# Layer folds moved to the first units, and two kinds of small VectorE work given to GpSimd, in a five-layer gated graph network

## The chip, the cores and the metric

The kernel runs on one core of a Trainium2 chip. The metric is the device time of one execution in microseconds (us); the runs' median is compared. Engines: TensorE (PE in rows; PEld is its weight load), VectorE (DVE), ScalarE (ACT), GpSimd (POOL) and SyncE (SP), which here issues DMAs.

## The reference, cut to what matters

64 graphs of 128 nodes with 128 features. Layer norm and relu, then five layers of a gated graph network with shared gate weights, then a masked residual:

```python
h = jnp.maximum(_layernorm(x, axis=-1), 0.0)
A = (adj != 0).astype(x.dtype)
for l in range(5):
    m = jnp.einsum('bnd,de->bne', h, weight[l])
    agg = jnp.einsum('bij,bid->bjd', A, m)
    h = _gru_cell(agg, h, w_ih, w_hh, b_ih, b_hh)
out = x + h * mask[..., None]
```

`_gru_cell` computes r and z as sigmoids of gi + gh, n = tanh(i_n + r * h_n), and (1 - z) * n + z * h.

## The kernel before, in words

The graphs are cut into 16 tiles of 4 graphs (512 columns). A unit is one layer of one tile; there are 80, and the tiles go in four groups of four: units 0 to 3 are layer 0 of tiles 0 to 3, units 4 to 7 their layer 1, and so on to unit 19; unit 20 is layer 0 of tile 4. Each engine has one instruction stream, written out by hand as a loop over units K with semaphores between engines.

The layer's weight is multiplied into the gate weights once, V_l = weight[l] x w_ih^T (a *fold*: one float32 product of 384 columns on TensorE into the bank `ps_f`, `fold(l)`, L370). ScalarE scales it to a float16 part `v_hi` (`v_high`, L482) and VectorE writes the rest as `v_lo` (`v_low`, L665). Every later product is three float16 products (high x high, high x low, low x high).

In unit K, TensorE does the nine products with h into `ps_r`, `ps_z`, `ps_hn`; the six products with s = A^T h into `ps_r` and `ps_z`, for which it waits for `s_lo` of VectorE; the aggregation of the next unit into `ps_s`, 16 products of 128 columns (as much as two wide ones); and three products into `ps_in[K % 2]`. ScalarE does `gate_r`, `gate_z`, `s_high` of the next unit, the high part of the previous unit's state (`state_high`) and `gate_n`. VectorE does `r_times_hn` (rhn, L608), `n_input` (L614), `s_low` of the next unit (L602), then side work, then `new_state`: a step that multiplies n by z - 1 (L620) and the subtraction that gives h (L625). GpSimd does zh = z * h (`kept`, L789), the low part of the previous state (`state_low`, L794, into hp), then its own side work. SyncE transposes states by DMA.

The side work prepares tiles 4 to 15, spread over ten units (stages 0 to 9) each; the first unit is 4, 7, 10, 13 for tiles 4 to 7, then 18, 23, and so on every five. Stage 0: `moments` (VectorE). Stage 1: `aggregate` and `opposite_mean` (minus_mean, L586; VectorE), `inverse_std` (GpSimd). Stages 3 and 4: normalization in halves (ScalarE). Stage 5: its high part (ScalarE) and low part (GpSimd, L777, into nat). Stage 6: `split` (ScalarE) and two DMA transposes. Stage 7: `adjacency`, the comparison with zero (VectorE, L593). Stages 8 and 9: `join`, in halves, a copy of 16-bit halves `halves_t` into the state (VectorE, L660). So tile 4's second join is in unit 13, tile 5's in units 15 and 16. Tiles 0 to 3 are prepared ahead of and in units 0 to 2, where TensorE also transposes or waits for `hp` by DMA.

The folds before: layer 0's in `first`, layer 1's in unit 0, those of layers 2, 3, 4 at the ends of units 6, 10, 14; the v parts of layer 1 are made in unit 2 and the others in the fold's own unit. While it waits in `first`, TensorE does filler products on zeros (`awake`).

Of the kernel before, what the change touches and what calls it, by code (L numbers as in the profile page):

```python
# [5 lines left out]
ALU = mybir.AluOpType  # L6
# [7 lines left out]
P = 128  # L14
TG = 4
# [21 lines left out]
def gnn_kernel(nc, x, xT, adj, mask_row, fold_lhs, w_ihT, w_hhT, bias_ih, bias_hh, ident, out):  # L37
# [44 lines left out]
    with ExitStack() as ctx:  # L82
        def sb(name, shape, dt=F32):
            return ctx.enter_context(nc.sbuf_tensor(name, shape, dt))
# [4 lines left out]
        def sem(name):  # L89
            return ctx.enter_context(nc.semaphore(name))  # L90
# [32 lines left out]
        var_eps = sb("var_eps", [P, 2, TG])  # L123
        eps = sb("eps", [P, TG])
        neg_half = sb("neg_half", [P, TG])
        rstd = sb("rstd", [P, 2, TG])
        minus_mean = sb("minus_mean", [P, 2, TG])
        shift = sb("shift", [P, 2, TG])
# [34 lines left out]
        bias_done, u_hi_done, u_lo_done = sem("bias_done"), sem("u_hi_done"), sem("u_lo_done")  # L163
        v_mm, v_hi_done, v_lo_done = sem("v_mm"), sem("v_hi_done"), sem("v_lo_done")

        bn_done, aggr_done, minus_done = sem("bn_done"), sem("aggr_done"), sem("minus_done")
        var_done, rstd_done = sem("var_done"), sem("rstd_done")
        shift_done, h0_done, a_done, t_mm = sem("shift_done"), sem("h0_done"), sem("a_done"), sem("t_mm")
        nat_hi_init, nat_lo_init = sem("nat_hi_init"), sem("nat_lo_init")
# [26 lines left out]
        def pair(buffer, t):  # L196
            return buffer[:, t % RING].rearrange("p g c -> p (g c)")

        def folding(K):

            return (K + 2) // FIRST if K % FIRST == FIRST - 2 and K < LAST * FIRST else 0

        block = ctx.enter_context(nc.Block())

# [77 lines left out]
        def _(pe):  # L282
# [85 lines left out]
                last.then_inc(t_mm, 1)  # L368

            def fold(l):  # L370
                if l:
                    pe.wait_ge(v_lo_done, l)
                nc.tensor.matmul(ps_f[:, 0:CG], block_of(fold_in, l), wih_sb[:], start=True, stop=True).then_inc(v_mm, 1)

            def awake(count):

# [3 lines left out]
            def first():  # L380
                pe.wait_ge(blank_set, 1)
                awake(16)
                pe.wait_ge(wih_loaded, 16)
                pe.wait_ge(fold_loaded, 16)
                fold(0)
                bound()
                pe.wait_ge(ident_loaded, 16)
                transpose_first(0)
                awake(4)

            def bound():
                pe.wait_ge(consts_set, 3)
# [4 lines left out]
            for K in range(N):  # L397
                if K:
                    h_products(K)
                else:  # L400
                    first_h_products()
                if K == N - 1:
                    break
                if K == 0:
                    fold(1)
                pe.wait_ge(s_lo_done, K + 1)
                if K < L * FIRST and K % FIRST == 0:
                    pe.wait_ge(v_lo_done, units[K][1] + 1)
                s_product(K, 0, ps_r).then_inc(r_mm, 1)
                s_product(K, 1, ps_z).then_inc(z_mm, 1)  # L410
                if K + 1 < FIRST:
                    transpose_first(K + 1)
                aggregate(K + 1)
                if K >= 2:
                    pe.wait_ge(h_done, K - 1)
                s_product(K, 2, ps_in[K % 2]).then_inc(in_mm, 1)
                if folding(K) > 1:
                    fold(folding(K))

        @block.scalar  # L420
        def _(act):
# [59 lines left out]

            def v_high(l):  # L482
                act.wait_ge(v_mm, l + 1)
                nc.scalar.activation(v_hi[:, l], ps_f[:, 0:CG], ACT.Copy, scale=scale[:, 0:1]).then_inc(v_hi_done, 1)

            def move_mask():

# [39 lines left out]
            for K in range(N):  # L527
                if K < N - 1:
                    gate_r(K)
                    if K == 0:  # L530
                        natural_high(2)
                    if K == 1:
                        gate_n(0)
                    gate_z(K)
                    s_high(K + 1)
                else:
                    gate_z(K)
                    gate_r(K)
                    move_mask()
                if K == 1:  # L540
                    natural_high(3)
                if K > 1 and units[K - 1][1] < LAST:
                    state_high(K - 1)
                if K == 0:
                    layernorm(3, 0)
                    layernorm(3, 1)
                else:
                    gate_n(K)
                if folding(K):
                    v_high(folding(K))  # L550
                if K < FIRST - 1:
                    transposed(K + 1)
                if K == 1:
                    state_high(0)
                if K in tile_at_stage[3]:
                    layernorm(tile_at_stage[3][K], 0)
                if K in tile_at_stage[4]:
                    layernorm(tile_at_stage[4][K], 1)
                if K in tile_at_stage[5]:
                    natural_high(tile_at_stage[5][K])  # L560
                if K in tile_at_stage[6]:
                    split(tile_at_stage[6][K])
# [3 lines left out]
        def _(dve):  # L566
# [97 lines left out]

            def v_low(l):  # L665
                dve.wait_ge(v_hi_done, l + 1)
                nc.vector.scalar_tensor_tensor(out=v_lo[:, l], in0=ps_f[:, 0:CG], scalar=scale[:, 0:1], in1=v_hi[:, l],
                                               op0=ALU.mult, op1=ALU.subtract).then_inc(v_lo_done, 1)

            def weight_bound():  # L670
# [60 lines left out]
            for K in range(N):  # L731
                r_times_hn(K)
                if K == 0:
                    opposite_mean(3)
                n_input(K)
                if K + 1 < N:
                    s_low(K + 1)
                if K == 0:
                    adjacency(3)
                if K in tile_at_stage[0]:  # L740
                    moments(tile_at_stage[0][K])
                if K in tile_at_stage[1]:
                    aggregate(tile_at_stage[1][K])
                    opposite_mean(tile_at_stage[1][K])
                if K in tile_at_stage[7]:
                    adjacency(tile_at_stage[7][K])
                for half in range(2):
                    if K in tile_at_stage[8 + half]:
                        join(tile_at_stage[8 + half][K], half)
                if K == 1:  # L750
                    new_state(0)
                if 0 < K < N - 1:
                    new_state(K)
                elif K:
                    masked_open(K)
                    last_result(K)
                if END <= K < N - 1:
                    masked_state(K)
                if folding(K):
                    v_low(folding(K))  # L760

        @block.gpsimd
        def _(pool):
            def inverse_std(t):
                pool.wait_ge(aggr_done, t + 1)
                if t >= 2:
                    pool.wait_ge(h0_done, 2 * (t - 1))
                nc.gpsimd.tensor_tensor(var_eps[:, t % 2], mean_var[:, t % 2, :, 1], eps[:], ALU.add).then_inc(var_done, 1)
                pool.wait_ge(var_done, t + 1)
                nc.gpsimd.tensor_tensor(rstd[:, t % 2], var_eps[:, t % 2], neg_half[:], ALU.pow).then_inc(rstd_done, 1)  # L770
                pool.wait_ge(minus_done, t + 1)
                pool.wait_ge(rstd_done, t + 1)
                nc.gpsimd.tensor_tensor(shift[:, t % 2], minus_mean[:, t % 2], rstd[:, t % 2], ALU.mult).then_inc(shift_done, 1)

            def natural_low(t):
                pool.wait_ge(nat_hi_init, t + 1)
# [45 lines left out]
            def first():  # L822
                nc.gpsimd.memset(eps[:], EPS).then_inc(consts_set, 1)
                nc.gpsimd.memset(neg_half[:], -0.5).then_inc(consts_set, 1)
                nc.gpsimd.memset(ones[:], 1.0).then_inc(consts_set, 1)
                pool.wait_ge(consts_set, 2)
                inverse_std(0)
                inverse_std(1)
                natural_low(0)
                inverse_std(2)  # L830
                natural_low(1)
                inverse_std(3)
                natural_low(2)

            first()
            for K in range(N):
                kept(K)
                if K == N - 1:
                    kept_result(K)
                    final(TILES - 2)  # L840
                if K == 0:
                    natural_low(3)
                if K and units[K - 1][1] < LAST:
                    state_low(K - 1)
                if K in tile_at_stage[1]:
                    inverse_std(tile_at_stage[1][K])
                if K in tile_at_stage[5]:
                    natural_low(tile_at_stage[5][K])
                if K == N - FINISH:
                    masked_last_h()  # L850
                if K in ending and ending[K] < starts[-1]:
                    masked_result(ending[K])
                if K in adding:
                    final(adding[K])
# [36 lines left out]
```

## Time and profile before

| | |
|---|---|
| median of 3 runs | 372.87 us (372.85 to 373.84) |
| profiled execution, its own time | 372.54 us |
| its span in the trace | 370.5 us |
| TensorE, VectorE, ScalarE, GpSimd busy | 97%, 88%, 81%, 68% of the span |
| granted TensorE clock, mean | 0.997 of full speed |

The profile is of one execution. Starts in its timeline are microseconds from the start of the span. "Busy" of TensorE includes overlap between products in its pipeline, so the distance between starts says more than the duration of one.

### The profile page before, as it was taken

The page shows a single profiled execution, that of the slowest core. Times are in us where ns is not written, and L with a number is a line of the kernel's source. Part 1 is how long each engine was busy: PE and PEld are TensorE (multiplying, and loading weights), DVE is VectorE, ACT ScalarE, POOL GpSimd, SP SyncE. Part 2 cuts the span into 40 slices and gives each one's busy share as a digit, 9 for nine tenths or more (in the row PEclk, how much of TensorE's full clock was granted, in tenths as well). Part 3 has the DMA queues.
Part 4 walks back from the last instruction along what each step waited for, and adds up shares of the span by engine and source line. Part 5 has one row for each costly group of instructions (what it writes and reads, how often), then busy time and mean ns, then how long its engine had stood idle before and what let it go on. Part 6 is the DMA issues. An engine that isn't in the chain of part 4 may idle for free.

```text
span 370.5 us, 6533 instructions
## 1 busy us (share of the span) xinstructions
PE 360.6 (97%) x2128; PEld 181.8 (49%) x2128; DVE 327.0 (88%) x604; ACT 299.7 (81%) x495; POOL 253.7 (68%) x244
## 2 busy tenths in 40 slices
PE   8999999999999999999999999999999999999992
PEld 3455555454455555555555555555545455555541
DVE  4967988999999999999999999999998987787886
ACT  5987788998869988898877889899877777777753
POOL 3765758668357878788655878878656777755574
PEclk9999999999999999999999999999999999999998
DMA  7634434849661693948624385765834543349522
GB/s 254 200 58 86 115 75 98 170 108 169 151 108 36 153 186 64 217 96 184 156 59 105 69 182 101 154 132 155 145 98 114 121 109 58 85 100 235 121 57 85
DMA packets 108512, 46.03 MB, mean 124 GB/s; under 512 B 97728, under 2 KB 98112, under 8 KB 108480
## 3 DMA queue, kind: packets, MB, share of 16 engines
q1 hardware_dynamic: 108336, 45.37, 55.0%
q8 instruction: 17, 0.28, 0.4%
q10 hardware_dynamic: 144, 0.26, 0.2%
q14 instruction: 15, 0.12, 0.1%
HBM read 17.57 MB, written 4.19 MB: 59 GB/s over the span
## 4 chain that ended last, share of the span: by engine, by line
PE 80%; DVE 9%; ACT 4%; issue 3%; DMA 2%; POOL 1%; SPq 0%; DVEq 0%; ACTq 0%; POOLq 0%
PE ps_r L284 8%; PE ps_z L285 8%; PE ps_z L286 8%; PE ps_z L284 8%; PE ps_r L286 8%; PE ps_r L285 8%; PE ps_s L358 4%; PE ps_s L357 4%; PE ps_in L286 4%; PE ps_in L285 4%; PE ps_in L284 4%; PE ps_hn L286 4%; PE ps_hn L284 4%; PE ps_hn L285 4%; DVE ps_in L614 2%
## 5 line engine op out<-in xcount | busy, mean ns | idle before, releaser
L789 POOL TENSOR_TENSOR zh<-z,h 128x512 f32<-128x512 f32 x80 | 101.9, 1274 | 90.4 <-ACT z L470 90.3
L464 ACT ACTIVATE r<-ps_r,b_sum,unscale 128x512 f32<-128x512 f32 x80 | 62.2, 778 | 38.1 <-PE ps_r L286 37.7
L474 ACT ACTIVATE ps_in<-ps_in,b_ih,unscale 128x512 f32<-128x512 f32 x80 | 60.0, 751 | 23.3 <-DVE ps_in L614 22.0
L794 POOL TENSOR_TENSOR hp<-h,hp 128x512 f16<-128x512 f32 x64 | 74.0, 1156 | 0.0
L608 DVE SCALAR_TENSOR_TENSOR rhn<-ps_hn,b_hn,r 128x512 f32<-128x512 f32 x80 | 59.8, 747 | 10.3 <-ACT r L464 10.1
L614 DVE TENSOR_TENSOR ps_in<-ps_in,rhn 128x512 f32<-128x512 f32 x80 | 56.0, 700 | 10.8 <-PE ps_in L286 5.0
L470 ACT ACTIVATE z<-ps_z,b_sum,unscale 128x512 f32<-128x512 f32 x80 | 61.6, 770 | 0.7 <-PE ps_z L286 0.7
L625 DVE TENSOR_TENSOR h<-zh,ps_in 128x512 f32<-128x512 f32 x76 | 52.3, 688 | 8.0 <-POOL zh L789 0.2
L620 DVE SCALAR_TENSOR_TENSOR ps_in<-z,ps_in 128x512 f32<-128x512 f32 x79 | 54.5, 690 | 5.0 <-ACT ps_in L474 5.0
L602 DVE TENSOR_TENSOR s_lo<-ps_s,s_hi 128x512 f16<-128x512 f32 x80 | 54.5, 681 | 0.1
L458 ACT CAST s_hi<-ps_s 128x512 f16<-128x512 f32 x80 | 46.6, 582 | 0.0
L357 PE MATMUL ps_s<-a,nat 128*128 128x128 f16 x320 | 44.3, 219 | 0.0
L358 PE MATMUL ps_s<-a,nat 128*128 128x128 f16 x320 | 44.3, 219 | 0.0
L480 ACT CAST hp<-h 128x512 f16<-128x512 f32 x64 | 40.7, 636 | 0.6 <-DVE h L625 0.6
L357 PEld LDWEIGHTS ps_s<-a,nat 128*128 128x128 f16 x320 | 31.3, 98 | 9.5 <-POOL nat L777 0.5
L358 PEld LDWEIGHTS ps_s<-a,nat 128*128 128x128 f16 x320 | 31.3, 98 | 9.0
L284 PE MATMUL ps_r<-hp,u_hi 128*128 128x512 f16 x79 | 30.0, 379 | 1.2 <-DMA hp<-nat 1.2
L284 PE MATMUL ps_r<-s_hi,v_hi 128*128 128x512 f16 x80 | 30.4, 380 | 0.5 <-DVE s_lo L602 0.4
L284 PE MATMUL ps_z<-s_hi,v_hi 128*128 128x512 f16 x80 | 30.3, 379 | 0.5 <-DVE s_lo L602 0.5
L285 PE MATMUL ps_r<-s_lo,v_hi 128*128 128x512 f16 x80 | 30.3, 379 | 0.0
L286 PE MATMUL ps_r<-s_hi,v_lo 128*128 128x512 f16 x80 | 30.3, 379 | 0.0
L285 PE MATMUL ps_z<-s_lo,v_hi 128*128 128x512 f16 x80 | 30.3, 379 | 0.0
(108 smaller groups left out, 742.2 us busy)
## 6 DMA issues: line engine op xcount, KB each, us to landing
x_in<-in_x SPq DMA_DIRECT2D x16, 256.0 KB, 4.1
adj_in<-in_adj SPq DMA_DIRECT2D x16, 256.0 KB, 3.3
x_out<-in_xT SPq DMA_DIRECT2D x16, 256.0 KB, 3.0
mask_in<-in_mask_row SPq DMA_DIRECT2D x16, 256.0 KB, 3.7
out<-x_out SPq DMA_DIRECT2D x15, 256.0 KB, 3.2
nat<-hp SPq DMA_TRANSPOSE x64, 3.1
fold_in<-in_fold_lhs SPq DMA_DIRECT2D x1, 320.0 KB, 3.6
out<-x_out ACTq DMA_DIRECT2D x1, 256.0 KB, 2.1
```

The source lines that it names most:

```text
L284: nc.tensor.matmul(ps[:], w_hi, m_hi, start=start, stop=False)
L285: nc.tensor.matmul(ps[:], w_hi, m_lo, start=False, stop=False)
L286: return nc.tensor.matmul(ps[:], w_lo, m_hi, start=False, stop=stop)
L357: nc.tensor.matmul(block_of(ps_s, q), block_of(nat_hi(t), q), a_q, start=True, stop=False)
L358: last = nc.tensor.matmul(block_of(ps_s, q), block_of(nat_lo(t), q), a_q, start=False, stop=True)
L464: nc.scalar.activation(r[:], ps_r[:], ACT.Sigmoid, bias=b_sum[:, 0:1], scale=unscale[:, 0:1]).then_inc(r_done, 1)
L470: nc.scalar.activation(z[:, K % 2], ps_z[:], ACT.Sigmoid, bias=b_sum[:, 1:2], scale=unscale[:, 0:1]).then_inc(z_done, 1)
L474: nc.scalar.activation(ps_in[K % 2][:], ps_in[K % 2][:], ACT.Tanh, bias=b_ih[:, 2:3], scale=unscale[:, 0:1]).then_inc(n_done, 1)
L608: nc.vector.scalar_tensor_tensor(out=rhn[:], in0=ps_hn[:], scalar=b_hn[:, 0:1], in1=r[:], op0=ALU.add, op1=ALU.mult).then_inc(rhn_done, 1)
L614: nc.vector.tensor_tensor(ps_in[K % 2][:], ps_in[K % 2][:], rhn[:], ALU.add).then_inc(npre_done, 1)
L789: nc.gpsimd.tensor_tensor(zh[:, K % 2], z[:, K % 2], h[:, t % RING], ALU.mult).then_inc(zh_done, 1)
L794: nc.gpsimd.tensor_tensor(h_lo(t), h[:, t % RING], h_hi(t), ALU.subtract).then_inc(h_lo_done, 1)
```

## The change

Layer 1's fold moves into `first`, into the bank `ps_in[1]`, in place of three of four filler products; layer 2's into unit 0; layer 3's to the end of unit 2; layer 4's to unit 10. The v parts of layers 1 and 2 are made in units 0 and 1, those of 3 and 4 in units 6 and 10. TensorE waits in unit 1, ahead of its products into `ps_in[1]`, until `v_lo` of layer 1 has been made from that bank. The adjacency comparison of tiles 4 to 7 goes from VectorE at stage 7 to GpSimd at stage 6 (units 10, 13, 16, 19), last in GpSimd's unit, in the form (x == 0) == 0. Minus the mean of tiles 4 to 15 goes from VectorE to GpSimd, between the power and the product in `inverse_std`, by a product with a constant -1, which GpSimd sets ahead of unit 0.

```diff
+        def pool_compares(t):
+            return FIRST <= t < starts[2]
         def folding(K):
-            return (K + 2) // FIRST if K % FIRST == FIRST - 2 and K < LAST * FIRST else 0
+            return (K + 2) // FIRST + 1 if K % FIRST == FIRST - 2 and FIRST < K < (LAST - 1) * FIRST else 0
+        def folded(l):
+            return ps_in[1] if l == 1 else ps_f
...
             def fold(l):
-                if l:
-                    pe.wait_ge(v_lo_done, l)
-                nc.tensor.matmul(ps_f[:, 0:CG], block_of(fold_in, l), wih_sb[:], start=True, stop=True).then_inc(v_mm, 1)
+                if l > 1:
+                    pe.wait_ge(v_lo_done, 1 if l == 2 else l)
+                nc.tensor.matmul(folded(l)[:, 0:CG], block_of(fold_in, l), wih_sb[:], start=True, stop=True).then_inc(v_mm, 1)
...
                 transpose_first(0)
-                awake(4)
+                fold(1)
+                awake(1)
...
                 if K == 0:
-                    fold(1)
+                    fold(2)
...
                 aggregate(K + 1)
+                if K == 1:
+                    pe.wait_ge(v_lo_done, 2)
                 if K >= 2:
                     pe.wait_ge(h_done, K - 1)
                 s_product(K, 2, ps_in[K % 2]).then_inc(in_mm, 1)
-                if folding(K) > 1:
+                if K == FIRST - 2:
+                    fold(3)
+                if folding(K) > 3:
                     fold(folding(K))
...
                 if K < FIRST - 1:
                     transposed(K + 1)
+                if K < 2:
+                    v_high(K + 1)
                 if K == 1:
                     state_high(0)
...
                     aggregate(tile_at_stage[1][K])
-                    opposite_mean(tile_at_stage[1][K])
-                if K in tile_at_stage[7]:
+                if K in tile_at_stage[7] and not pool_compares(tile_at_stage[7][K]):
                     adjacency(tile_at_stage[7][K])
...
+                if K == 0:
+                    v_low(1)
                 if K == 1:
                     new_state(0)
+                    v_low(2)
...
-                pool.wait_ge(minus_done, t + 1)
+                if t >= FIRST:
+                    nc.gpsimd.tensor_tensor(minus_mean[:, t % 2], mean_var[:, t % 2, :, 0], neg_one[:], ALU.mult).then_inc(
+                        minus_done_pool, 1)
+                    pool.wait_ge(minus_done_pool, t - FIRST + 1)
+                else:
+                    pool.wait_ge(minus_done, t + 1)
...
+            def adjacency(t):
+                pool.wait_ge(adj_loaded[t % ADJ], 16 * (t // ADJ + 1))
+                nc.gpsimd.tensor_scalar(a[:, t % RING], adj_in[:, t % ADJ], 0.0, 0.0, ALU.is_equal, ALU.is_equal).then_inc(a_done, 1)
...
                 natural_low(2)
+                nc.gpsimd.memset(neg_one[:], -1.0).then_inc(neg_one_set, 1)
+                pool.wait_ge(neg_one_set, 1)
...
                     natural_low(tile_at_stage[5][K])
+                if K in tile_at_stage[6] and pool_compares(tile_at_stage[6][K]):
+                    adjacency(tile_at_stage[6][K])
```

## Rows read from the trace of the kernel before

**Rows 1.** The page, part 1: engine, busy us, share, instructions; weight loads are PEld.

```profile
PE 360.6 (97%) x2128; PEld 181.8 (49%) x2128; DVE 327.0 (88%) x604; ACT 299.7 (81%) x495; POOL 253.7 (68%) x244
```

**Rows 2.** Chain that ended last, end of unit 6: start us, us, what.

```profile
44.94 0.65 PE ps_f L373 x2
45.59 0.22 PE ps_r L284
```

**Rows 3.** TensorE's timeline, units 13 and 16: start us, us, engine line op.

```profile
73.79 0.38 PE L286 MATMUL ps_hn<-hp,u_lo 128*128 128x512 f16 x1
74.30 0.39 PE L284 MATMUL ps_r<-s_hi,v_hi 128*128 128x512 f16 x1
...
87.73 0.38 PE L286 MATMUL ps_hn<-hp,u_lo 128*128 128x512 f16 x1
88.48 0.39 PE L284 MATMUL ps_r<-s_hi,v_hi 128*128 128x512 f16 x1 [0.37 <-DVE s_lo L602]
```

**Rows 4.** TensorE's timeline in front and at the end of unit 2.

```profile
8.97 1.03 PE L378 MATMUL ps_in<-blank 128*128 128x512 f16 x4
...
26.48 0.38 PE L286 MATMUL ps_in<-s_hi,v_lo 128*128 128x512 f16 x1
27.44 0.39 PE L284 MATMUL ps_r<-hp,u_hi 128*128 128x512 f16 x1 [0.58 <-DMA hp<-nat]
```

**Rows 5.** ScalarE's timeline, units 0 to 2; idle time and its end in brackets.

```profile
19.95 0.78 ACT L464 ACTIVATE r<-ps_r,b_sum,unscale 128x512 f32<-128x512 f32 x1 [0.59 <-PE ps_r L286]
...
24.84 0.62 ACT L480 CAST hp<-h 128x512 f16<-128x512 f32 x1 [0.62 <-DVE h L625]
...
28.44 0.57 ACT L484 ACTIVATE v_hi<-ps_f,scale 128x384 f16<-128x384 f32 x1
```

**Rows 6.** VectorE's timeline, units 1 and 2.

```profile
20.77 0.75 DVE L608 SCALAR_TENSOR_TENSOR rhn<-ps_hn,b_hn,r 128x512 f32<-128x512 f32 x1 [2.18 <-ACT r L464]
...
27.64 0.68 DVE L602 TENSOR_TENSOR s_lo<-ps_s,s_hi 128x512 f16<-128x512 f32 x1
...
29.95 0.61 DVE L667 SCALAR_TENSOR_TENSOR v_lo<-ps_f,scale,v_hi 128x384 f16<-128x384 f32 x1
```

**Rows 7.** Timelines of VectorE and ScalarE, units 11 and 12.

```profile
69.81 0.66 DVE L586 TENSOR_SCALAR minus_mean<-mean_var 128x4 f32<-128x4 f32 x1
...
70.71 0.68 DVE L620 SCALAR_TENSOR_TENSOR ps_in<-z,ps_in 128x512 f32<-128x512 f32 x1
...
72.10 0.75 DVE L608 SCALAR_TENSOR_TENSOR rhn<-ps_hn,b_hn,r 128x512 f32<-128x512 f32 x1
...
70.52 0.78 ACT L464 ACTIVATE r<-ps_r,b_sum,unscale 128x512 f32<-128x512 f32 x1
```

**Rows 8.** Timelines of ScalarE, VectorE and GpSimd, unit 10.

```profile
61.21 0.78 ACT L464 ACTIVATE r<-ps_r,b_sum,unscale 128x512 f32<-128x512 f32 x1 [0.54 <-PE ps_r L286]
...
63.56 0.68 DVE L602 TENSOR_TENSOR s_lo<-ps_s,s_hi 128x512 f16<-128x512 f32 x1
64.16 0.86 DVE L572 BATCH_NORM_STATS2 bn<-x_in 128x6 f32<-128x128 f32 x4
...
63.96 1.15 POOL L794 TENSOR_TENSOR hp<-h,hp 128x512 f16<-128x512 f32 x1
```

**Rows 9.** Timelines of VectorE and GpSimd, units 13 and 21.

```profile
79.06 0.45 DVE L660 COPY h<-halves_t 128x512 uint16<-128x512 uint16 x1
...
114.01 1.28 DVE L660 COPY h<-halves_t 128x512 uint16<-128x512 uint16 x1
...
114.92 1.46 POOL L800 TENSOR_TENSOR mask_in<-mask_in,h 128x512 f32<-128x512 f32 x1
```

**Rows 10.** Groups of GpSimd instructions: count, busy us, mean ns, idle before, releaser.

```profile
L789 POOL TENSOR_TENSOR zh<-z,h 128x512 f32<-128x512 f32 x80 | 101.9, 1274 | 90.4 <-ACT z L470 90.3
...
L825 POOL MEMSET ones<- 128x128 f32 x1 | 0.2, 204 | 0.0
...
L823 POOL MEMSET eps<- 128x4 f32 x1 | 0.1, 101 | 0.3 <-POOLq L862 0.3
```

More of the change, by code:

```diff
@@ L125, in gnn_kernel @@
         neg_half = sb("neg_half", [P, TG])
+        neg_one = sb("neg_one", [P, TG])
         rstd = sb("rstd", [P, 2, TG])
@@ L164, in gnn_kernel @@
         v_mm, v_hi_done, v_lo_done = sem("v_mm"), sem("v_hi_done"), sem("v_lo_done")
-        bn_done, aggr_done, minus_done = sem("bn_done"), sem("aggr_done"), sem("minus_done")
+        bn_done, aggr_done, minus_done, minus_done_pool, neg_one_set = sem("bn_done"), sem("aggr_done"), sem("minus_done"), sem("minus_done_pool"), sem("neg_one_set")
         var_done, rstd_done = sem("var_done"), sem("rstd_done")
@@ L483, in v_high @@
                 act.wait_ge(v_mm, l + 1)
-                nc.scalar.activation(v_hi[:, l], ps_f[:, 0:CG], ACT.Copy, scale=scale[:, 0:1]).then_inc(v_hi_done, 1)
+                nc.scalar.activation(v_hi[:, l], folded(l)[:, 0:CG], ACT.Copy, scale=scale[:, 0:1]).then_inc(v_hi_done, 1)
             def move_mask():
@@ L666, in v_low @@
                 dve.wait_ge(v_hi_done, l + 1)
-                nc.vector.scalar_tensor_tensor(out=v_lo[:, l], in0=ps_f[:, 0:CG], scalar=scale[:, 0:1], in1=v_hi[:, l],
+                nc.vector.scalar_tensor_tensor(out=v_lo[:, l], in0=folded(l)[:, 0:CG], scalar=scale[:, 0:1], in1=v_hi[:, l],
                                                op0=ALU.mult, op1=ALU.subtract).then_inc(v_lo_done, 1)
```

## The prediction, made before the changed kernel was run

> **What bounds the kernel now.** I read part 1 of the page first: TensorE is busy 97% of the span [rows 1]. That alone is weak, because a pipelined engine also shows as busy, so I next read TensorE's timeline and compared starts. The chain of waits gives the yardstick: a 512-column f16 product takes 0.22 us of the chain and a fold 0.65 us, and the next product starts as the fold ends [rows 2]. Starts further apart than that are real gaps. From 27.44 us to the last unit but one I find only three, all where the products with s wait for s_lo from VectorE: ahead of 74.30 (the start before it is 0.51 back, so 0.30 of gap) and ahead of 88.48 (0.75 back, 0.54 of gap) [rows 3], and one of 0.06 that I leave standing. So units 4 to 79 are bound by TensorE's own work, except units 13 and 16, where VectorE is late. In front there are two more gaps, both before first-layer products that wait for a transposed hp; the second lies between 26.48 and 27.44, which is 0.96 - 0.22 = 0.74 us idle [rows 4]. The reader should see three kinds of time: columns that must be streamed, gaps in front that other work can fill, and two gaps caused by VectorE.
>
> **The folds.** Their number stays five. Before, three of them (layers 2, 3, 4) stand at the ends of units 6, 10, 14 in the stretch without gaps, so each lengthens the run by 0.65 [rows 2], and there are two more like it. After, only layer 4's does, in unit 10. Where do the others go?
> Layer 1's goes in front of unit 0, in place of three of four filler products: the four start at 8.97 [rows 4] and last 4 x 0.22 = 0.87; a fold and one filler last 0.65 + 0.22 = 0.87. Cost nothing; if uncovered, at most 0.65.
> Layer 2's takes layer 1's old place in unit 0, the same instruction for the same instruction: nothing.
> Layer 3's goes to the end of unit 2, into the 0.74 us gap: 0.65 fits with 0.09 to spare. It waits for v_lo of layer 2, so that must be there by 26.48 + 0.22 = 26.7.
> The halves of v move too. ScalarE's v_hi takes 0.57; in unit 0 it stands before r, which was preceded by 0.59 us idle, in unit 1 before the cast of h, preceded by 0.62 idle [rows 5]. Both fit, barely. VectorE's v_lo takes 0.61: in unit 0 it lies in the 2.18 us idle before 20.77; in unit 1 it comes after the new state of unit 0 and pushes unit 1's state and unit 2's rhn, n input and s_lo by up to 0.61. That s_lo started at 27.64 [rows 6] and takes 0.68; it would end at 28.9. TensorE first does nine products from 27.44 and wants it at 27.44 + 9 x 0.217 = 29.39, so 0.5 is left. The v_lo that stood at 29.95 [rows 6] is gone and VectorE has caught up by unit 3. v_lo of layer 2 would end by 25.4 (v_hi from 24.22, the start of that idle, 0.57, then 0.61), ahead of 26.7. The new wait in unit 1 (products into the bank that held layer 1's fold) is for a v_lo finished at about 20.5 (v_hi from 19.36, 0.57, then 0.61), wanted about 1.3 after r's start at 19.95, for three wide products, four transposes and the aggregation lie between: 21.2; behind it on TensorE would stand all of unit 2. Nothing.
> So the folds give 2 x 0.65 = **-1.30 us**.
>
> **VectorE's relief and its price.** Removed: comparisons of tiles 4 to 7 (units 11, 14, 17, 20) and twelve minus_mean. In unit 11 the two stand between 69.81 and the next step at 70.71, 0.90 us [rows 7]. Unit 13's gap of 0.30 follows directly and should go. Unit 14 also loses a v_lo, so unit 16's gap of 0.54 should go. Together **-0.84**. Elsewhere TensorE does not wait for VectorE and the removal is worth nothing.
>
> Now what is put in. I need a clock inside a unit, taken from unit 10: its r starts at 61.21; s_lo at +2.35, side work of VectorE at +2.95, moments, 0.86 long, end at +3.8; GpSimd's h_lo runs from +2.75 to +3.90 [rows 8]. From the step that multiplies by z - 1 to the next rhn VectorE needs 72.10 - 70.71 = 1.39 [rows 7]. A rhn follows 0.82 after r (19.95 and 20.77 [rows 5, 6]), so the next is due at +0.82 + 4.33 = +5.15 (a unit is 20 x 0.217), and that step must start by +3.75. Lateness up to about 0.45 costs TensorE nothing: unit 12's r started at 70.52, so its rhn was due at 71.34 and came at 72.10 [rows 7], 0.76 late, and the gap was 0.30.
> The join (a copy of halves_t into h) is the sensitive step. With GpSimd idle it takes 0.45; at 114.01, begun while GpSimd was in h_lo, it took 1.28, and GpSimd's queued next instruction, listed from 114.92, lasted 1.46 [rows 9] where such products average 1.27 [rows 10]. So a join waits for the running GpSimd instruction and then gets in at the boundary, ahead of the queued one. The rule in the Trainium skill (SBUF — State Buffer, Who interferes with whom) is the same: VectorE in a two-port mode and GpSimd exclude each other for a whole instruction, and issue order decides. It speaks against this change, which puts four long GpSimd instructions beside the joins.
> Unit 12 joins with no moments ahead: it arrives at +2.95, h_lo holds until about +3.9, the step with z starts at +4.1 (at 114.01 the join ended 0.3 after the boundary and the next instruction overlaps its end by 0.1), 0.35 late. Unit 13 has moments and a join: it arrives at 3.8 + 0.35 = about +4.15. GpSimd is out of h_lo at +3.9 and before had nothing queued, so the join at 79.06 was free [rows 9]. After, tile 5's comparison starts at +3.9 and holds the join for its whole length D: the step with z starts at D + 4.1, which is D + 0.35 late, and s_lo of unit 15 stalls TensorE by D + 0.35 - 0.45 = D - 0.1.
> In unit 16 (tile 6) there are no moments, the join arrives during h_lo and gets in before the comparison; units 10 and 19 have no join that meets theirs. None.
>
> D is not in the trace: a one-input comparison, 128x512, on GpSimd. Below: memsets take 0.101 for 4 and 0.204 for 128 columns, so a pass that only writes 512 is 0.10 + 4 x 0.10 = 0.50. Above: the two-input f32 product at 1.274 [rows 10]. It reads one operand rather than none or two; I take the middle, 0.85. The Trainium skill (GPSIMD Engine Reference, Performance versus the Vector engine) gives 769 ns for a tight one-input loop over 512 elements; with that estimate the stall is 0.08 smaller and the sum 0.08 better. No row here shows it.
> So the price is 0.85 - 0.1 = **+0.75** (0.40 to 1.17). GpSimd's own load: its products waited 90.4 us in 80 units for z [rows 10], 1.1 a unit; a minus_mean adds at most 0.2 there and the one memset before unit 0 about 0.1. Nothing for D below about 2.
>
> **Sum** against the profiled execution's own 372.54: -1.30 - 0.84 + 0.75 = -1.39, giving 371.15. The median of the runs stands 0.33 above that execution, so I predict **371.5** for the median. A difference of 0.3% (1.1 us) is what a measurement of this kernel can tell from none.
>
> **Rivals.**
> *No collision.* If unit 12's join slips in before h_lo (it arrives 0.2 after h_lo starts, and GpSimd may be later after its extra minus_mean), unit 13's join arrives inside h_lo too, gets in at the boundary, and nothing stalls: -1.30 - 0.84 = -2.14, 370.7. For it: the margin is 0.2. Against: the reference unit puts it on the wrong side. Chance 0.25.
> *Slow comparison: slower.* A comparison could be costly software on GpSimd. The unit 15 stall is D - 0.1, so the gain is gone at D = 2.14 + 0.1 = 2.2, and the kernel is over 0.3% slower from D = 3.4, where z times h of unit 14 begins to be late as well: at D = 3.5, -2.14 + 3.4 = +1.3, 374.1. For it: no comparison on GpSimd stands in the trace. Against: the 80 plain products of the same size average 1.274 [rows 10]. Chance 0.15, half of it slower, half inside 0.3%.
> *The folds aren't free in front.* ScalarE's margins are 0.02 and 0.05 and the gap's is 0.09; a late transposed hp, or v_lo of layer 2 coming late, leaves one fold uncovered: -1.39 + 0.65 = -0.74, 372.1; two uncovered, 372.8. Chance 0.10.
> *Other collisions* of the new GpSimd work with joins, outside my clock: another 1 to 3 us, 372.5 to 374.5. Chance 0.05.
> The likeliest case keeps 0.45, with its own range 371.1 to 371.9 from D's bounds (-1.74 to -0.97).
>
> **Numbers.** Faster by over 0.3% means below 371.75: three quarters of the likeliest case (D up to 1.1) plus the case without collision, 0.34 + 0.25, with a little of the folds case: 0.60. Slower: 0.075 + 0.03 and a rest for the unknown, 0.12. Within: 0.28. The range of 370.4 to 372.8 leaves out the slow comparison and the worst collisions.
>
> **What would show it.** TensorE's rows: fold right after the products of unit 2, hp's wait there shrinking from 0.58 to under 0.1; no fold in units 6 and 14; no gap before units 13 and 16's products with s; a gap of about 0.75 before unit 15's, with the second join of tile 4 lasting D + 0.3 or so beside tile 5's comparison. GpSimd's row of comparisons gives D. I am wrong if that join is short, if D is over 1.3, or if a front unit starts later than before.

## The result, and the profile after

| | before | changed |
|---|---|---|
| median of 22 runs each | 372.87 us | 371.67 us (370.94 to 373.14) |
| ratio to before, 95% interval | | 0.9969 (0.9962 to 0.9976) |
| profiled execution: own time, span | 372.54, 370.5 | 371.11, 369.2 |

The change makes the kernel 0.31% faster, 1.2 us. The forecast was 371.5; the time came out close to it, and half of its reasons did not hold.

The distances between starts on TensorE are the reading to begin with. The stretch from the first product of unit 3 to the first of unit 79 is the cleanest measure, because the front differs between executions (unit 3 starts between 27.35 and 29.03 in the fourteen profiles of this study). That spread arises ahead of unit 0, in part where the first fold waits for its weights by DMA (for 1.23 in the profile that starts unit 3 at 29.03). From the second transpose on TensorE in front to unit 3's first product it is 18.33 to 18.41 in twelve of the profiles, 18.64 in e4 and 18.75 in the kernel before; e3, whose folds are as before too, has 18.36, so the moved folds cost nothing there. Before, it is 359.61 - 27.44 = 332.17; after, 358.33 - 27.35 = 330.98; so -1.19, nearly all of the span's -1.3.

TensorE's timeline of the changed kernel, units 2, 14, 15, 17 and 18 (start us, us, engine line op); the rows to compare are [rows 3, 4]:

```profile
26.61 0.81 PE L382 MATMUL ps_f<-wih_sb,fold_in 128*128 128x384 f32 x2
27.35 0.39 PE L293 MATMUL ps_r<-hp,u_hi 128*128 128x512 f16 x1
...
79.78 0.38 PE L295 MATMUL ps_in<-s_hi,v_lo 128*128 128x512 f16 x1
80.29 0.38 PE L293 MATMUL ps_r<-hp,u_hi 128*128 128x512 f16 x1
...
82.01 0.38 PE L295 MATMUL ps_hn<-hp,u_lo 128*128 128x512 f16 x1
82.41 0.39 PE L293 MATMUL ps_r<-s_hi,v_hi 128*128 128x512 f16 x1
...
93.34 0.38 PE L295 MATMUL ps_in<-s_hi,v_lo 128*128 128x512 f16 x1
93.84 0.38 PE L293 MATMUL ps_r<-hp,u_hi 128*128 128x512 f16 x1
...
95.57 0.38 PE L295 MATMUL ps_hn<-hp,u_lo 128*128 128x512 f16 x1
95.93 0.39 PE L293 MATMUL ps_r<-s_hi,v_hi 128*128 128x512 f16 x1
```

Layer 3's fold lies in unit 2's gap, of which 0.09 is left: free, as forecast. No fold stands in units 6 and 14, and the gaps of 0.30 and 0.54 ahead of units 13's and 16's products with s are gone. But subtract from each pair of starts the 0.21 to 0.22 between products that don't wait: new gaps of 0.30 and 0.19 in unit 15 and 0.29 and 0.15 in unit 18, plus 0.08 in unit 17, 1.00 in all (each good to 0.01). Two are of a kind that was not there: ahead of products with *h* (80.29, 93.84). These wait until ScalarE has read the bank that they overwrite, to work out r (the reset gate) from it.

ScalarE's timeline, units 13 and 14, shows why r was late:

```profile
74.11 0.78 ACT L478 ACTIVATE r<-ps_r,b_sum,unscale 128x512 f32<-128x512 f32 x1 [0.56 <-PE ps_r L295]
...
76.98 0.75 ACT L488 ACTIVATE ps_in<-ps_in,b_ih,unscale 128x512 f32<-128x512 f32 x1 [0.43 <-DVE ps_in L630]
77.66 0.87 ACT L442 ACTIVATE h<-x_in,shift,rstd 128x128 f32<-128x128 f32 x2
78.43 1.03 ACT L467 COPY halves<-h 128x1024 uint16<-128x1024 uint16 x1
79.37 0.78 ACT L478 ACTIVATE r<-ps_r,b_sum,unscale 128x512 f32<-128x512 f32 x1
```

n of unit 13 (the row that writes `ps_in`) waits 0.43 for VectorE and starts 2.87 after r; behind it stand half a normalization of one tile and the split of another; r of unit 14 starts 5.26 after r of unit 13, where a unit is 4.33. It is 0.93 late, and ends at 80.15, 0.14 before the product that waits for it. Unit 17's r is late in the same way (5.32 after unit 16's, its end 0.14 ahead of 93.84).

VectorE's joins and what GpSimd was doing, units 12 to 15 (two timelines):

```profile
72.73 1.38 DVE L676 COPY h<-halves_t 128x512 uint16<-128x512 uint16 x1
...
78.23 0.68 DVE L676 COPY h<-halves_t 128x512 uint16<-128x512 uint16 x1
...
86.21 1.45 DVE L676 COPY h<-halves_t 128x512 uint16<-128x512 uint16 x1
...
72.62 1.17 POOL L821 TENSOR_TENSOR hp<-h,hp 128x512 f16<-128x512 f32 x1
...
77.99 1.93 POOL L800 TENSOR_SCALAR a<-adj_in 128x512 f16<-128x512 f32 x1
...
86.19 1.16 POOL L821 TENSOR_TENSOR hp<-h,hp 128x512 f16<-128x512 f32 x1
```

The join of unit 12 is held by h_lo (the `hp` rows of GpSimd) and ends 0.3 after it, as forecast, and so does that of unit 15, which arrives 0.02 after h_lo has begun. The join of unit 13 meets the comparison, as forecast, 0.24 after its start; but it is over after 0.68, 1.0 us before the comparison ends. And the comparison is long: in the list of GpSimd's groups (count, busy us, mean ns)

```profile
L800 POOL TENSOR_SCALAR a<-adj_in 128x512 f16<-128x512 f32 x4 | 7.9, 1978 | 0.0
```

So D, the length of a comparison, is 1.98, beyond the forecast's 1.27, and it did not matter here, because the join was not held for D.

### The profile page after: what moved, and what is told of

It reads as the page before. It is cut to its first block, busy times and chain, and to the rows that moved or that the text cites. A ratio compares the mean times of both kernels' runs of the same rounds, so it can differ in the third digit from the quotient of the medians.

```text
span 369.2 us, 6528 instructions
## 1 busy us (share of the span) xinstructions
PE 360.0 (98%) x2125; PEld 181.1 (49%) x2125; DVE 322.8 (87%) x588; ACT 299.8 (81%) x495; POOL 263.6 (71%) x261
## 4 chain that ended last, share of the span: by engine, by line
PE 90%; DVE 4%; DMA 2%; POOL 2%; issue 1%; ACT 1%; DVEq 0%; POOLq 0%
PE ps_r L293 9%; PE ps_z L294 9%; PE ps_z L293 9%; PE ps_r L294 9%; PE ps_z L295 9%; PE ps_r L295 9%; PE ps_s L366 5%; PE ps_s L367 5%; PE ps_in L295 4%; PE ps_hn L294 4%; PE ps_in L293 4%; PE ps_in L294 4%; PE ps_hn L295 4%; PE ps_hn L293 4%; DMA hp<-nat 1%
```

## The experiments

Two theories were put to the chip. *Lateness*: joins held by h_lo make n late; half a normalization and the split behind it make r late; a fold at the end of unit 14 used to cover that in unit 15. *Collision* (the prediction's): the comparison holds the join for its whole length. The table gives, for the profiled execution of each kernel, TensorE's gaps in units 11 to 18 (worked out from starts) and the stretch from unit 3's first product to unit 79's, and the ratio to the kernel before, run beside it, over all runs ("(1)": one execution, so no ratio). h15 is the gap ahead of unit 15's products with h, s13 that ahead of unit 13's products with s, T17 a wait of unit 17's aggregation (eight products of 128 columns, not sixteen; it stands in unit 16) for the transposed state.

| kernel | gaps | sum | stretch | median | ratio (95%) |
|---|---|---|---|---|---|
| before | s13 .30, s16 .54, s18 .06 | 0.89 | 332.17 | 372.87 | 1 |
| changed | h15 .30, s15 .19, s17 .08, h18 .29, s18 .15 | 1.00 | 330.98 | 371.67 | 0.9969 (.9962 to .9976) |
| e1 folds only | s13 .31, h15 .09, s15 .15, s16 .42, h18 .08, s18 .16 | 1.19 | 331.23 | 372.01 | 0.9976 (.9966 to .9987) |
| e2 compare back | s13 .25, h15 .21, s15 .16, s16 .35, h18 .20, s18 .16 | 1.31 | 331.54 | 371.97 | 0.9974 (.9963 to .9984) |
| e3 GpSimd only | s17 .19, h18 .30, s18 .16 | 0.64 | 331.89 | 372.59 | 0.9988 (.9978 to .9998) |
| e4 late joins | s15 .12, h18 .11, s18 .16 | 0.38 | 330.31 | 371.35 | 0.9953 (.9939 to .9967) |
| e5 fold in 14 | s12 .05, s14 .11, s17 .15, h18 .30, s18 .16 | 0.76 | 331.30 | 371.37 | 0.9960 (.9944 to .9976) |
| e6 compare at join | z14 .23, T17 1.08, s17 .74, h18 .30, s18 .16 | 2.50 | 332.69 | 373.22 (1) | |
| e7 split first | s15 .15, T17 .72 | 0.86 | 330.84 | 371.28 | 0.9955 (.9938 to .9973) |
| e8 both orders | s15 .36, T17 1.08, s18 .35 | 1.78 | 331.72 | 371.79 | 0.9963 (.9949 to .9978) |
| e9 one compare | h15 .29, s15 .20, T17 .79, s18 .06 | 1.33 | 331.32 | 372.17 (1) | |
| e10 late joins, fold in 14 | s12 .06, h18 .11, s18 .16 | 0.32 | 330.25 | 371.35 | 0.9952 (.9940 to .9964) |
| e11 changed again | h15 .29, s15 .21, T17 .91, s18 .06 | 1.46 | 331.44 | 372.29 | 0.9976 (.9964 to .9988) |
| e12 split first, fold in 14 | none | 0 | 329.98 | 370.85 | 0.9934 (.9919 to .9948) |

(z14 waits, like T17, between z's products and the aggregation. Three kernels hold one more stall far behind: e2 0.25 at 135.6, e5 0.57 at 340.3, e6 0.17 at 129.7.) The stretches follow the gaps: subtract the sum from each, and the kernels whose folds of layers 1 to 3 lie in the first three units stand within 0.3 of 329.98 (e5, with its extra stall of 0.57, at 330.5); before and e3, with two folds more in the stretch, stand at 331.3, 1.3 above.

**e1: the folds alone.**

```diff
-                if K in tile_at_stage[7] and not pool_compares(tile_at_stage[7][K]):
+                if K in tile_at_stage[7]:
...
+                    opposite_mean(tile_at_stage[1][K])
...
```

(The lines of GpSimd's comparison and minus_mean go out with it.)

> The folds moved as in the change; comparisons and minus_mean of all tiles back on VectorE. Theory of lateness (VectorE's join is held about 1 us by h_lo, so n_input and n come late, and with half a normalization and the split behind them ScalarE's r is late; a fold at the end of unit 14 used to cover that): the folds give -1.3, the gap of 0.3 ahead of unit 13's products with s stays, and units 14 to 18 hold gaps of 0.6 to 1.0 in all, so about 1.0 to 1.4 below the kernel before, 371.5 to 371.9. Theory of collision (GpSimd's comparison holds the join for its whole 2 us): no comparison there, so gaps as in the kernel before, 0.84, and 1.3 below it, 371.55, the join of unit 13 back at 0.45. Total time hardly tells them apart; the places of the gaps do.

372.01, and unit 13's join was 0.45. The places are those of lateness: s13 as before, then 0.89 in units 15 to 18. The folds alone are worth 0.9 us and not 1.3: 0.3 of their gain turns into new gaps.

**e3: GpSimd's part alone** (folds, v parts and fillers as before; the GpSimd lines of the diff kept).

> The folds where they were before; comparisons of tiles 4 to 7 and minus_mean on GpSimd as in the change. Lateness: no gap ahead of unit 13; the fold at the end of unit 14 covers the late r of unit 14, so of the four new gaps only that of unit 18 and some 0.1 to 0.2 on s_lo stay: 0.3 to 0.6 below the kernel before, 372.3 to 372.6. Collision: the stall of unit 15 is 2.0 - 0.1 = 1.9, of which the fold covers 0.65: 0.4 above the kernel before, 373.3.

372.59. The stall of 1.9 that a held join would give isn't there; h15 is gone under unit 14's fold and h18, where no fold stands, is not. This speaks against collision. GpSimd's part alone is worth 0.3 us.

**e4: joins after the new state.**

```diff
-                for half in range(2):
-                    if K in tile_at_stage[8 + half]:
-                        join(tile_at_stage[8 + half][K], half)
                 if K == 0:
                     v_low(1)
...
                     new_state(K)
...
+                for half in range(2):
+                    if K in tile_at_stage[8 + half]:
+                        join(tile_at_stage[8 + half][K], half)
```

> As changed, but VectorE's joins come after the new state of their unit and not ahead of it, so that they no longer meet h_lo. Lateness: joins of units 12 and 15 fall from 1.4 to about 0.4, n_input of units 13 and 16 comes 1.74 to 1.85 after r and not 2.1 to 2.2, r of units 14 and 17 is 0.4 less late, the two gaps ahead of products with h (0.30, 0.29) go and the s_lo ones shrink to under 0.1 each: 0.6 to 0.8 below the changed kernel, 370.9 to 371.1. Collision: unit 13's join meets the comparison still, 1 us or more of stall stays, no faster than the changed kernel, 371.7 or more.

The stretch is 0.67 shorter than the changed kernel's and the median 0.3 below it (expected 0.6 to 0.8; the five runs' interval reaches to the changed kernel's). Joins of units 12 and 15 in VectorE's timeline:

```profile
75.03 0.75 DVE L676 COPY h<-halves_t 128x512 uint16<-128x512 uint16 x1
...
88.15 0.88 DVE L676 COPY h<-halves_t 128x512 uint16<-128x512 uint16 x1
```

They fell from 1.38 and 1.45 only to 0.75 and 0.88, since they now meet GpSimd's low part of the input; but behind the new state there is room for that: n of unit 13 starts 2.54 after r instead of 2.87, r of unit 14 4.92 after r of unit 13 instead of 5.26, and h15 is gone. The first link of lateness is shown: a join ahead of the new state makes n late. Whether its hold does, or the join alone, this run doesn't tell; e6 does.

**e5: layer 4's fold back in unit 14.**

```diff
-            return (K + 2) // FIRST + 1 if K % FIRST == FIRST - 2 and FIRST < K < (LAST - 1) * FIRST else 0
+            return {6: 3, 14: 4}.get(K, 0)
```

> As changed, but layer 4's fold and its v parts are back in unit 14 instead of unit 10. Lateness: the fold hides ScalarE's late r, the gap of 0.30 ahead of unit 15's products with h goes, unit 11 shows no gap for want of a fold in unit 10, and the run is 0.3 below the changed kernel, 371.35. Collision: the fold is 0.65 wherever it stands and the join is no less held: 371.65, no change.

371.37. h15 is hidden: r of unit 14 is as late as in the changed kernel (5.35 after unit 13's, against 5.26), but it ends 0.50 ahead of unit 15's first product. Unit 18's gaps stay, unit 12 shows 0.05 and unit 14 0.11. The last link, that a fold there covered a late r, is shown by its place in the profile; the time alone does not tell this kernel from the changed one.

**e2: comparisons back on VectorE.**

```diff
-                if K in tile_at_stage[7] and not pool_compares(tile_at_stage[7][K]):
+                if K in tile_at_stage[7]:
...
-                if K in tile_at_stage[6] and pool_compares(tile_at_stage[6][K]):
-                    adjacency(tile_at_stage[6][K])
```

> As changed, but the comparisons of tiles 4 to 7 are back on VectorE (units 11, 14, 17, 20); minus_mean stays on GpSimd and the folds stay moved. Lateness: the comparison takes 0.33 on VectorE where it is not held, in units that have no join, so it costs little: gaps of units 13 to 18 in all 0.8 to 1.2, as in the changed kernel (1.0), the time within 0.3 of it, 371.4 to 372.0. Collision: without a comparison on GpSimd the late stall goes: 0.8 or more faster than the changed kernel, 370.9 or less.

371.97, within 0.3 of the changed kernel: moving the comparisons neither costs what collision says nor brings much. s13 is back and h15 smaller: the stalls change place.

**e6: the comparison laid across the join.**

```diff
+                if K in tile_at_stage[8] and pool_compares(tile_at_stage[8][K]):
+                    adjacency(tile_at_stage[8][K])
                 if K and units[K - 1][1] < LAST:
                     state_low(K - 1)
...
-                if K in tile_at_stage[6] and pool_compares(tile_at_stage[6][K]):
-                    adjacency(tile_at_stage[6][K])
```

> As changed, but GpSimd's comparison of tiles 4 to 7 comes in units 12, 15, 18, 21, between its product and h_lo, so that the first join of each of them (at +2.95 after r) begins 0.2 after the comparison has. If a comparison holds the join for its whole length, those joins last 1.9 to 2.2 us and the run is slower by 1 us or more than the changed kernel. If it lets the join in earlier, as unit 13's join of 0.68 suggests, they last 0.5 to 0.8.

Timelines of VectorE and GpSimd, unit 12:

```profile
73.12 0.79 DVE L676 COPY h<-halves_t 128x512 uint16<-128x512 uint16 x1
...
72.99 1.94 POOL L800 TENSOR_SCALAR a<-adj_in 128x512 f16<-128x512 f32 x1
```

The join starts 0.13 after the comparison and ends 0.92 after the comparison's start, 1.0 before its end. So this join, in the same place as the changed kernel's but 0.59 shorter, brings n of unit 13 to 2.48 after r, from 2.87: the hold itself makes n late. The stretch is 1.7 longer than the changed kernel's, but by another way: the comparison now stands ahead of h_lo, and the states that h_lo completes are transposed late (z14, T17). The time is of one execution, 373.22, which the changed kernel's slowest runs reach too (373.14, and 373.45 in e11).

**e9: one comparison in place of two** (GpSimd computes x == 1, the same for entries of 0 and 1 only).

```diff
-                nc.gpsimd.tensor_scalar(a[:, t % RING], adj_in[:, t % ADJ], 0.0, 0.0, ALU.is_equal, ALU.is_equal).then_inc(a_done, 1)
+                nc.gpsimd.tensor_scalar(a[:, t % RING], adj_in[:, t % ADJ], 1.0, None, ALU.is_equal).then_inc(a_done, 1)
```

> As changed, but GpSimd's comparison of tiles 4 to 7 is one operation, x == 1, in place of the two (x == 0) == 0 (the same on entries of 0 and 1, not on other values). If the comparison's 1.98 us are its arithmetic, it falls to 0.9 to 1.4; if they are a fixed cost of the instruction on GpSimd, it stays at 1.9 to 2.0. Lateness: the time doesn't follow, 371 to 372.5. Collision: a join held for the whole length would shorten with it.

```profile
L800 POOL TENSOR_SCALAR a<-adj_in 128x512 f16<-128x512 f32 x4 | 6.2, 1550 | 0.0
```

1.55 in GpSimd's list of groups: neither of the two expectations. The second operation costs 0.43; what the remaining 1.55 consists of is not shown. Unit 13's join again ends 0.92 after the comparison's start, though the comparison there takes 1.50 and not 1.93, so what holds this join does not depend on D.

**e7: the split a unit earlier, the input's high part a unit later.**

```diff
+                if K in tile_at_stage[6]:
+                    natural_high(tile_at_stage[6][K])
                 if K in tile_at_stage[5]:
-                    natural_high(tile_at_stage[5][K])
-                if K in tile_at_stage[6]:
-                    split(tile_at_stage[6][K])
+                    split(tile_at_stage[5][K])
```

(and in step with it GpSimd's low part at stage 6 and comparison at stage 5, and the transpose of halves ahead of that of nat.)

> As changed, but each tile's split comes one unit earlier and the high part of its normalized input (with GpSimd's low part) one unit later, and GpSimd's comparison one unit earlier. Units 13 and 16 then hold half a normalization and a 0.53 cast on ScalarE instead of half a normalization and a 0.93 split. Lateness: r of units 14 and 17 is 0.4 less late (about 0.55 instead of 0.95), so the gaps ahead of units 15's and 18's products with h (0.30, 0.29) go: 0.4 to 0.7 below the changed kernel, 371.0 to 371.3. Were r's lateness not ScalarE's load but VectorE's alone, the gaps would stay and the time with them.

371.28. h15 is gone with ScalarE's load taken from unit 13: the join of unit 12 is still held (1.27 long) and n of unit 13 starts 2.77 after r, but r of unit 14 starts 4.74 after unit 13's, not 5.26, and ends 0.37 ahead of the next unit's first product. This shows the middle link. h18 is gone too, but that proves less here: T17 is new, 0.72, and holds TensorE back ahead of it, and in e11, with the split where it was, h18 is gone as well. e12, which has no T17, shows it.

**e8: both orders** (the diffs of e4 and e7).

> Both changes of order together: joins after the new state, and the split ahead of the high part. Lateness: both sources are gone, the gaps of units 13 to 18 fall from 1.0 to under 0.2: 0.8 to 1.0 below the changed kernel, 370.7 to 370.9, and below the kernel with late joins alone by 0.2 to 0.4.

371.79, where 370.7 to 370.9 was expected. GpSimd's low part now falls in units 13 and 16, and the late joins meet it there: 0.97 and 1.43 long, s15 and s18 of 0.36 and 0.35, and T17 of 1.08.

**e10 and e11: late joins with the fold in unit 14** (the diffs of e4 and e5)**, and the changed kernel again, on one chip.**

> As changed, with late joins and with layer 4's fold and v parts in unit 14. Lateness: the late joins leave gaps of 0.12, 0.11 and 0.16 (0.39 in all); the fold in unit 14 hides nothing more of ScalarE's lateness there, as that gap is gone already, so 371.1 to 371.4, as with late joins alone, and 0.3 to 0.5 below the changed kernel. If the two remedies were of separate causes, they would add up: 0.6 to 0.9 below the changed kernel, 370.8 to 371.0.

> The changed kernel once more, on the chip of the kernel with late joins and the fold in unit 14, to compare with that one: 371.3 to 371.9.

371.35 against 372.29. The two remedies don't add, as lateness says. But the changed kernel was 0.4 above the upper end of its expectation, and its profile here holds a stall that its first profile doesn't. The chain of waits of e11, around 84 (start us, us, what):

```profile
84.16 5.64 DMA nat<-hp
89.80 0.05 issue
89.84 0.23 PE ps_s L366
```

The transpose of unit 13's state took 5.64 us to land, where that kernel's slowest landing near there was 4.3 in the first profile and 4.5 in the kernel before. T17 stands in five of the nine profiles without the fold of unit 14 and in none of the five with it, which looks as if the fold gave the transpose 0.65 more time. It did not: from the issue of that transpose to the moment when TensorE wants it there are 4.39 to 5.07 in the eight profiles without the fold other than e6, 4.46 to 4.75 in e3, e5, e10 and e12 with it, and 5.25 in the kernel before. What differs is the landing: 5.2 to 5.6 in e7, e8, e9 and e11, 3.6 to 4.8 in the others. (In e6 the issue itself was late, 2.98 ahead of the need.) The stall of e5 at 340.3 is such a landing too, 5.69, at a place that no edit touches.

**e12: split first and the fold in unit 14** (the diffs of e7 and e5).

> The split ahead of the high part, and layer 4's fold and v parts in unit 14. With the split ahead alone the gaps ahead of products with h were gone, but the aggregation in unit 16 waited 0.72 for a DMA transpose of the state of unit 13. If that wait is the transpose's slack, used up because unit 14 no longer holds a fold's 0.65, the fold brings it back: a wait of under 0.15 there, gaps of units 13 to 18 under 0.3 in all, 370.6 to 371.0, below every kernel so far. If the wait comes from the changed order on the DMA queue alone, 0.5 or more of it stays and the time is 371.2 or more.

370.85, ratio 0.9934 (0.9919 to 0.9948): faster than before and, by its interval, than the changed kernel (not than e7, whose interval it overlaps). One stage of the span (stretch, length, busy time and instructions of TensorE, its weight load, VectorE, ScalarE and GpSimd, then granted clock, DMA share, GB/s), in the changed kernel and then in e12:

```profile
75.00:89.00 14.00, 13.85 (x84) 6.64 (x82) 13.29 (x27) 12.97 (x23) 11.97 (x13) 1.00 0.69 139
```

```profile
75.00:89.00 14.00, 14.00 (x86) 7.25 (x85) 13.20 (x28) 13.28 (x23) 12.30 (x13) 1.00 0.66 133
```

TensorE shows no gap in units 3 to 78, and the stretch is 2.19 shorter than before: the two folds' 1.30 and the old gaps' 0.89. h18 is gone without a T17 ahead of it: r of unit 17 starts 4.75 after unit 16's and ends 0.37 ahead of the need. That T17 is gone is luck of this execution, and the expectation's reason for it is not shown: the transpose was issued 4.51 ahead of the need, as in e7 (4.52), and landed in 3.6 instead of 5.2.

## Why the prediction was right, and where it was not

The two parts of the forecast can be set against the two runs that have one part each. Folds: -1.30 forecast, -0.94 measured (before to e1; -0.91 from e3 to the changed kernel). Relief and its price: -0.84 + 0.75 = -0.09 forecast, -0.28 measured (before to e3; -0.25 from e1 to the changed kernel). The sum, -1.39 forecast and -1.19 measured in the stretch, came closer than the folds' part did, because their error, 0.36 too good, and that of the other part, 0.19 too bad, partly cancel. That much of the hit is luck.

**Folds, -1.30: right as a count of columns, wrong as a gain.** Two folds left the stretch, all three front places were free (the last gap there is 0.09, as worked out), and the v parts cost nothing that the front shows. But "each lengthens the run by 0.65" was wrong for unit 14's. That fold lay where ScalarE's r was late, and covered it. e1 is 0.9 below before and not 1.3.

**Relief, -0.84: right in its places, not as a gain.** The gaps of units 13 and 16 went, and e1 and e2, with the comparisons on VectorE, keep s13 (0.31, 0.25) and an s16 (0.42, 0.35). But VectorE, earlier by the relief, meets h_lo with unit 12's join nearly at its start (0.11 after it instead of 0.71; the join lasts 1.38 instead of 0.77), and the time comes back as gaps further on.

**Collision, +0.75: the step that failed.** The clock inside the unit was right: unit 13's join arrived 4.12 after r (forecast 4.15) and the comparison began at 3.88 (3.9). But "tile 5's comparison ... holds the join for its whole length D" was wrong: the join ends 0.92 after the comparison's start and needs 0.45 itself, so it is held for the comparison's first 0.47. D's bounds were wrong too: 1.98 lies above the row taken as the upper one, because a two-input product is no bound for a comparison. With the measured D the forecast's own formula gives a stall of 1.98 - 0.1 = 1.9 and 372.6, above the 371.9 at which its likeliest case ends; the wrong hold and the wrong D hid each other. The rival "no collision" had no stall but gave another reason, and its 370.7 did not come either.

**What stood in its place** was not among the rivals: 1.00 of gaps, 0.59 of it ahead of products with h, from a late r on ScalarE; the rest, ahead of products with s, is VectorE late in the units behind. The step that let it through is "Lateness up to about 0.45 costs TensorE nothing". The working had the lateness of unit 13 (a join held in unit 12, 0.35) and stopped at VectorE; it did not carry it on to n and through ScalarE's queue, which in units 13 and 16 holds 1.7 of side work between n and the next r (77.66 to 79.37). For the next s_lo the allowance held: unit 14's products with s have no gap. Over ScalarE it did not: n of unit 13, 0.47 late (2.87 after r, where unit 17's is 2.40), cost 0.30 ahead of unit 15. The sum came out at -1.39 against -1.19 in the stretch because 1.00 of new gaps took the place of the 0.81 forecast (0.75 and the 0.06 left standing). The prediction named "that join is short" and "D is over 1.3" as signs that it was wrong; both came.

**The shared port, rule and row.** The Trainium skill's rule that the two engines exclude each other for a whole instruction (SBUF — State Buffer, Who interferes with whom) holds for h_lo, a subtraction of two tensors: joins of 1.38 and 1.45, over 0.3 after h_lo's end. For the comparison the measurement differs: unit 13's join was kept out for 0.47 of 1.93, and for the same 0.47 of the 1.50 of e9. The 769 ns that the Trainium skill gives for a tight loop over 512 elements (GPSIMD Engine Reference, Performance versus the Vector engine) differ from this comparison too: it takes 1.98 with two operations and 1.55 with one.

What stays open: why the transpose of unit 13's state lands in 3.7 in one execution of the changed kernel and in 5.64 in another (e11). It is not the program, which is the same, and not the chip alone, as e10, run beside e11, has 3.7; how often it happens was not counted.

## What to carry to other kernels

A product on the bound engine is worth its columns only if nothing else was waiting beneath it: before taking it away, list for each other engine how late it is at that place. Lateness is to be followed through every queue that it reaches (here VectorE's join, ScalarE's n, its queue, r, TensorE) and not only to the first that shows a wait. Gaps of 0.1 to 0.3 don't show in the list of TensorE's waits; distances between starts show them.

## What the runs showed of the hardware that was not expected

A comparison of 128x512 on GpSimd takes 1.92 to 1.95 us undisturbed with two operations and 1.50 to 1.51 with one, against 1.16 to 1.27 for a two-tensor product or subtraction. A copy of 16-bit halves on VectorE that arrives 0.13 to 0.34 after the comparison's start is over 0.92 to 0.94 after that start (in six profiles, with 1.93 and with 1.50). Copies that arrived 0.78 to 1.30 after it took 0.44 to 0.46, as if GpSimd were idle. But one that arrived 1.44 after it (e10, unit 13) took 0.81 and ended 0.31 after the comparison, as behind h_lo:

```profile
79.79 0.81 DVE L676 COPY h<-halves_t 128x512 uint16<-128x512 uint16 x1
...
78.35 1.94 POOL L800 TENSOR_SCALAR a<-adj_in 128x512 f16<-128x512 f32 x1
```

So the comparison keeps the copy out near its start and, in this one case, near its end, and not between. It was itself stretched in two situations: to 2.11 where the copy was already waiting when it started (unit 16 of the changed kernel), and to 2.22 where the copy came at 1.30 (e4).
